# Layer 3 attention: each key load as two transfers of 16 rows, in place of one transfer whose outer dimension is the repetition

## The diff under test

Each key load of 32 rows, `[2, 16, 2048]` with an outer dimension of step 0, is replaced by two transfers of the same 16 rows of 8 KB, one to each block of 16 partitions. The bytes read and written stay the same. The counts on the semaphores follow: six transfers of a tile instead of four. The same is done for the four tiles that the stage before loads.

```diff
@@ the stage before (tiles 0 to 3)
-                    k_rows = batch_rows(c.k_parts, n, b).unsqueeze(0)
-                    sp.dma_start(whole(c.k3[base:base + ROWS3, n, :]),
-                                 k_rows.broadcast_to([2, 2 * DQ3, H3 * D])).then_inc(s["p_loaded"], 16)
+                    for m in range(2):
+                        sp.dma_start(whole(c.k3[base + 2 * DQ3 * m:base + 2 * DQ3 * (m + 1), n, :]),
+                                     batch_rows(c.k_parts, n, b)).then_inc(s["p_loaded"], 16)
...
-            sp.wait_ge(s["p_loaded"], 80 * BUF3 + 16)
+            sp.wait_ge(s["p_loaded"], 112 * BUF3 + 16)
@@ the attention itself, load(a)
-                    q_rows, k_rows = batch_rows(c.q_parts, a.t, b).unsqueeze(1), batch_rows(c.k_parts, a.t, b).unsqueeze(0)
+                    q_rows = batch_rows(c.q_parts, a.t, b).unsqueeze(1)
                     sp.dma_start(whole(q[base:base + R, a.n, :]),
                                  q_rows.broadcast_to([2 * DQ3, 2, H3 * D])).then_inc(s[qk_loaded[a.n]], 16)
-                    sp.dma_start(whole(k[base:base + R, a.n, :]),
-                                 k_rows.broadcast_to([2, 2 * DQ3, H3 * D])).then_inc(s[qk_loaded[a.n]], 16)
+                    for m in range(2):
+                        sp.dma_start(whole(k[base + 2 * DQ3 * m:base + 2 * DQ3 * (m + 1), a.n, :]),
+                                     batch_rows(c.k_parts, a.t, b)).then_inc(s[qk_loaded[a.n]], 16)
...
-                pool.sem_inc(s[qk_loaded[n]], 64)
+                pool.sem_inc(s[qk_loaded[n]], 96)
...
-                    pe.wait_ge(s[qk_loaded[a.n]], 64 * a.g + 64)
+                    pe.wait_ge(s[qk_loaded[a.n]], 96 * a.g + 96)
```

## What the kernel has to compute

```python
def _L3_xattn_ref(q, k, v, gamma):        # B=64, Dq=64, Lq=Lk=256
    h = 8
    dq, dv = Dq // h, Dv // h
    qh = q.reshape(B, h, dq, Lq)
    kh = k.reshape(B, h, dq, Lk)
    vh = v.reshape(B, h, dv, Lk)
    scale = 1.0 / jnp.sqrt(jnp.asarray(dq, dtype=q.dtype))
    qk = jnp.einsum('bhdq,bhdl->bhql', qh, kh) * scale
    sm = jax.nn.softmax(qk, axis=-1)
    ret = jnp.einsum('bhql,bhdl->bhdq', sm, vh)
    return gamma * ret.reshape(B, Dv, Lq)

x = x + _L3_xattn_ref(_layernorm(x, axis=-1), ctx_2048, ctx_2048, L3_xattn_gamma)
```

## Baseline

| | before |
|---|---|
| median of 3 runs | 2380.81 us (2373.28 to 2384.88) |
| the profiled execution, its own time | 2383.63 us |
| span of its profile | 2381.8 us |
| mean granted TensorE clock | 0.882 |
| busy share: PE, DVE, ACT, POOL | 78%, 66%, 42%, 38% |

### Profiler output for the unedited kernel

One profiled execution on the slowest core, in us unless ns is written; L12 is line 12 of the kernel. 1 busy time (PEld: TensorE's weight loads), 2 busy tenths in 40 slices (PEclk: granted clock), 3 DMA queues, 4 the chain that ended last, 5 costly groups with the idle time before them and its releaser, 6 DMA issues. The chain is left out here.

```text
span 2381.8 us, 43488 instructions
## 1 busy us (share of the span) xinstructions
PE 1854.0 (78%) x14587; PEld 1389.2 (58%) x14590; DVE 1561.0 (66%) x3825; ACT 988.7 (42%) x2422; POOL 893.6 (38%) x1043
## 2 busy tenths in 40 slices
PE   6989644797976888988878977766666666699993
PEld 5879421686655777777767874333333333356772
DVE  7966711767577999999976658655566664454446
ACT  4732310243234555555533324554555556443331
POOL 3500045433274666666653001222223223472331
PEclk9989756898887999999989996888788888899997
DMA  7811065502050000000011101333333331423336
GB/s 214 297 53 43 10 173 118 180 6 65 2 145 1 1 0 0 0 0 0 0 33 37 40 1 45 93 95 94 93 97 98 93 93 55 136 105 101 107 108 232
DMA packets 148834, 182.46 MB, mean 77 GB/s; under 512 B 38274, under 2 KB 130674, under 8 KB 144562
## 3 DMA queue, kind: packets, MB, share of 16 engines
q1 hardware_dynamic: 138849, 158.04, 22.0%
q0 software_dynamic: 9808, 22.23, 3.1%
HBM read 121.78 MB, written 56.79 MB: 75 GB/s over the span
## 5 line engine op out<-in xcount | busy, mean ns | idle before, releaser
L2884 DVE TENSOR_REDUCE mx<-bank 128x2 f32<-128x512 f32 x512 | 324.1, 681 | 221.4 <-PE bank L2762 220.8
L2856 ACT ACTIVATE e<-bank 128x512 f32<-128x512 f32 x512 | 281.1, 595 | 269.1 <-PE bank L2784 264.3
L2784 PE MATMUL bank<-q,k 64*128 64x256 f32 x1024 | 150.7, 377 | 184.9 <-DMA q<-rows 156.1
L2784 PEld LDWEIGHTS bank<-q,k 64*128 64x128 f32 x1024 | 92.6, 221 | 308.3 <-DMA q<-rows 169.6
L1914 POOL TENSOR_TENSOR q_l<-q_l,rot_l 64x512 f32<-64x512 f32 x128 | 162.3, 1268 | 130.8 <-DVE rot_l L2112 130.8
L2799 PE MATMUL bank<-e,val 128*32 128x256 f32 x2048 | 186.0, 440 | 1.3 <-ACT e L2856 0.6
L2762 PE MATMUL bank<-k,q 62*128 62x256 f32 x1024 | 125.4, 328 | 12.9 <-DVE mx L2884 9.1
L1946 PE MATMUL bank<-qcT,wq_abs 96*128 96x128 f32 x1024 | 127.2, 284 | 0.0
L2729 POOL TENSOR_TENSOR on<-nd,rec 128x512 f32<-128x512 f32 x32 | 41.0, 1280 | 219.6 <-DMA rec<-rec_rows 219.6
L1946 PEld LDWEIGHTS bank<-qcT,wq_abs 96*128 96x128 f32 x1024 | 121.3, 198 | 2.6
L1971 PE MATMUL bank<-wvo,rd_l 128*128 128x256 f32 x512 | 116.4, 380 | 0.0
(11 more groups left out here) (445 smaller groups left out, 4755.5 us busy)
## 6 DMA issues: line engine op xcount, KB each, us to landing
k<-k_parts SPq DMA_DIRECT2D x64, 256.0 KB
q<-q_parts SPq DMA_DIRECT2D x64, 256.0 KB
got<-rows SPq DMA_DIRECT2D x71, 129.0 KB, 2.2
k_parts<-k_parts_a SPq DMA_DIRECT2D x64, 128.0 KB, 3.2
moe_rows<-zero_a SPq DMA_DIRECT2D x16, 512.0 KB
w<-in_e0w SPq DMA_DIRECT2D x16, 512.0 KB, 3.6
q_parts<-parts SPq DMA_DIRECT2D x64, 128.0 KB, 5.8
rec<-rec_rows SPq DMA_DIRECT2D x64, 128.0 KB, 2.5
```

The costliest lines, as they stand in the source:

```text
L2784: last = nc.tensor.matmul(scoresT(r)[:, lt * D:(lt + 1) * D], k[used, b, at + lt * P:at + lt * P + P], q[used, b, at:at + D], start=True, ...
L2856: nc.scalar.activation(e[:, slot(i, r), :, :].rearrange("p k n -> p (k n)"), scoresT(r)[:, :], ACT.Exp).then_inc(s["exp_ready"], 1)
L2884: v.tensor_reduce(mx[:, a.n, r % 2, 0, at:at + 2], scores(r)[:, :].rearrange("p (a n) -> p a n", a=2), AX.X, ALU.max, negate=True).then_in ...
```

## Expected

No engine was taken as the limit in layer 3 attention: TensorE waited for small transfers behind key loads on two DMA engines. Clock gain and new waits about cancelling, 2381 - 156 = 2225 us, range 2195 to 2280 us.

## Timing with the edit

The edit saved 7.4% of the run time.

| | before | after |
|---|---|---|
| median | 2380.11 us (10 runs) | 2203.37 us (9 runs, 2191.85 to 2215.67) |
| ratio, 95% interval | | 0.9262 (0.9236 to 0.9289) |
| profiled execution: span | 2381.8 us | 2211.5 us |
| mean granted TensorE clock | 0.882 | 0.915 |
| attention: first to last turned scores | 1448.7 to 2025.4 us | 1450.8 to 1854.0 us |

The change saves 177 us. The last row places it: the attention of layer 3 is 576.7 us long before and 403.2 us after, 173.5 us less, and starts only 2.1 us later.

The account below looks back on a forecast made before the run.

Parts of the forecast that it names:

- Two DMA engines do the key loads: Layer 3 attention: each 256 KB key load, with outer dimension 2, lies on two of 16 DMA engines.
- The loads drain in about 5 us after the change: Layer 3 attention: spread over 16 engines, a tile's loads drain in about 5 us instead of some 14 us.
- The price of two more issues of 0.6 us each, on a queue which has room: SyncE's queue: the split adds two issues of about 0.6 us each, for which the queue has room.
- The small transfers are late because they are queued behind the keys: Layer 3 attention: transfers laying the maxima into q queue behind 256 KB of keys; TensorE stands still 156.1 us in all.
- period less the stall of 5.46 us: Per attention tile: the 19.4 us period less TensorE's 5.46 us stall gives 13.9 us.
- a clock that gives back "a little": TensorE's clock, 0.50 at the end of the stall, should stay up and give back a little time.
- all 156 us of the wait: Layer 3 attention: nearly all of TensorE's 156 us wait for the small transfers comes off the time.
- new small waits: Layer 3 attention: new small waits take about as much as the better clock gives back.
- VectorE's floor of 12.5 us: Per attention tile: VectorE needs near 12.5 us, 10.9 us for 16 maxima and an estimated 1.6 us of small work.
- The first four tiles bring nothing: Loads of the first four tiles end well before they are needed, so changing them gains nothing.
- The way to end not faster: Attention: small transfers' latency or inverse stores cause the stalls; about 2410 us; within 0.5% had chance 0.04, slower 0.02.

## Afterwards

### Why the prediction was right in its outcome, and which step missed

The kernel got faster by 177 us (ratio 0.9262), and the main cause is the number of DMA engines that carry a key load. With an outer dimension of 2, the 512 KB of keys of a tile lay on two of 16 DMA engines, and the period of a tile in the attention followed from a loop of DMA issues that waited for their drain: 18.9 us. With an outer dimension of 16 they are spread, and the period is 12.7 us. Two transfers with an outer dimension of 2 took 2378.8 us, one transfer with the old repetition and an outer dimension of 16 took 2200.2 us. Halving the transfers and dropping the repetition give nothing without it.

- **Two DMA engines do the key loads: right, with the backlog taken too small.** The prediction read it from a DMA share of 0.15 and 40 GB/s at the end of a stall, and put 256 KB ahead of the small transfers; a tile has two such loads, 512 KB. The count of packets under 512 B confirms it: 1919 more after the change, where 2 against 16 engines for each transfer ask for 1920.
- **The loads drain in about 5 us after the change: right, counted from the last issue.** Median time from issue to landing is 5.3 us for one key transfer over the whole kernel; the four of a tile are issued over 2.8 us before that.
- **The price of two more issues of 0.6 us each, on a queue which has room: the price was smaller, the room thin.** Two transfers were issued in 1.03 us where one took 0.67 or 0.61, about 0.8 us more per tile. But SyncE's issues now take 10.8 of the 12.4 us from one tile's first keys to the next's.
- **The small transfers are late because they are queued behind the keys: the place was right, the mechanism too narrow.** With the keys issued on ScalarE's queue the time stayed at 2372.1 us; the transfers that lay the maxima then went out ahead of the keys and held the turned scores only 10.1 us, but another small transfer, the gather of the denominators, issued at 1656.38 on a queue without keys, landed at about 1670.5, and VectorE stood 176.2 us for such gathers. What binds is the work on two engines and the issues that wait for it, not the order within one queue.
- **The sum, "period less the stall of 5.46 us", and a clock that gives back "a little": this step missed.** It took the period for compute plus a wait that can be subtracted, 19.4 - 5.5 = 13.9 us. The wait was a remainder instead. With the stall filled with matmuls the clock was 0.95 and the turned scores 340 ns in place of 377, and the time did not fall (ratio 1.002). In the tile looked at, the period before was 15.2 us from the first issue of keys to the issue that waits for a small store behind them, plus 3.6 us of further issues. The one after is nearer the compute itself, at a clock of 1.00 throughout. So the saving is 6.2 us per tile (18.9 less 12.7 us) and not 5.5 us.
- **Two terms of the sum were mis-sized, in opposite directions.** The prediction let all 156 us of the wait come off and set the clock against new small waits, as about equal. TensorE's idle time fell by 120 us, 36 us short, as 24.3 us of the old wait stayed and the waits for ScalarE grew (27.9 to 40.0 us before the turned scores). The same matmuls took 53 us less at the better clock. The clock is thus the larger term by 17 us, and 156 + 17 = 173 us is what the stage gained. That the forecast of 2225 us lies within 22 us of the measured 2203 us owes something to these two errors cancelling in part. The clock paid only because the loop shortened with it: with the stall filled and the loop as it was, it bought nothing.
- **VectorE's floor of 12.5 us: too high.** It added 16 durations of 0.681 us to 10.9 us and 1.6 us of small work. The 512 maxima after the change took 321.1 us of busy time, 10.0 us per tile, and all of VectorE's work together 258.5 us in 300 us, which at a period of 12.7 us is 10.9 us per tile. With one transfer of outer dimension 16 the period was 12.1 us, below the supposed floor. The forecast did not rest on it.
- **The first four tiles bring nothing: right.** The attention starts at 1450.8 us after and 1448.7 us before.
- **The way to end not faster, latency of the small transfers or the chain of inverse stores around them: excluded as the cause.** Their own form was never touched, and the wait for the small transfers fell from 156.1 to 24.3 us. The chain of stores is part of the loop, but it was long because of the keys ahead of it: SyncE waited 122.8 us for these stores before and 36.2 us after.

After the change the loop of issues and waits (8.8 + 3.6 = 12.4 us in one tile) is about as long as the compute. With one transfer in place of two, which spares SyncE's queue two issues per tile, the turned scores waited almost for ScalarE alone (50.2 of 51.1 us), and SyncE's queue waited for VectorE (`inv`) in place of the small store. The queue's waits after the change, then with the one transfer (us in total, times, longest; L86 is a helper's line):

```profile
SPq L86 <- DMA rec_rows<-inv: 36.2, 27, 3.0
SPq L86 <- DVE inv L2893: 9.6, 7, 2.4
```

```profile
SPq L86 <- DVE inv L2892: 42.6, 32, 4.6
SPq L86 <- DMA rec_rows<-inv: 3.7, 3, 1.4
```

The profiled period was 12.1 us against 12.7 us, but the profiled execution after the change, 2213.3 us, was among its longer ones, and the one time of 2200.2 us lies within the range of the change (2192 to 2216 us). So a gain of one transfer over two is not shown, and that the spared issues are the reason was not tested.

### What to carry to other kernels

When DMA looks idle and yet everything waits for it, read the share in units of one engine, with the rate beside it: 0.11 to 0.15 of 16 engines at 40 to 46 GB/s were two here, and a transfer whose outermost dimension is 2 goes to two. Put a dimension of 16 outermost, by turning the order of a repetition or by splitting the transfer; here the two ended at 2200 and 2203 us. Before subtracting a wait from a period, ask what would set the period if the compute were faster: here filling the wait with work changed nothing, since DMA was the loop and the wait only its remainder. And once the transfers are spread, look at the queue that issues them: here its issues filled 10.8 of 12.4 us.

### What the runs showed of the hardware

- The number of engines goes by the outermost dimension of the source as it is written, not by the number of rows or bytes: the same 16 rows of 8 KB as [2, 8] and [16] differ by 175 us in the kernel (2378.8 against 2203.4 us). The destination had 16 or 32 rows throughout and was not varied. The packets under 512 B count the engines to within one (128 more for 64 more transfers on two engines, 895 more for 64 transfers on 16 in place of two, 383 more for 128 on four against 64 on two).
- Two DMA engines alone moved 46 GB/s in the stall with the keys on ScalarE's queue, about 23 GB/s each, and 40 GB/s in that of the kernel before.
- A second queue does not get small transfers past a backlog of keys: a gather of 8 KB transfers took about 14 us.
- The DMA share is no measure of the rate: in the window 1500 to 1800 us it is 0.32 at 95 GB/s before, 0.43 at 128 GB/s with four engines, 0.72 at 140 GB/s after, and 0.61 at 148 GB/s with one transfer on 16. It can also pass 1 (1.33 at 303 GB/s from 1521 to 1522 us after the change). Whether spreading costs the engines efficiency is not shown by it.
- A stall of 5.5 us on TensorE leaves it at a granted clock of 0.50 (the lower of its two levels, 1.2 GHz) for the first matmuls afterwards; after the change, where it waits at most 2.0 us for the small transfers, the clock is 1.00 over the window 1500 to 1800 us.
